# Five engine queues reordered up to the second layer of a fused cross-attention kernel, and two buffers moved in SBUF

## What was changed

All five lists are made anew up to about the start of the second layer; behind it they are the same but for a few steps at the seam. In the load queue o 0 now stands ahead of k 5 and k 6, o 2 ahead of k 6, q 4 and v 4, and o 1 ahead of v 5; k 4 stands behind q 1 and v 2, and k 5 behind q 2, q 3, v 3 and o 0. Five low parts (k 3, o 2, k 6, q 5, k 7) go from GpSimd to VectorE. The work of each engine is otherwise the same. Three spaces in SBUF move the keys' buffers (kT) and what follows them by 96 bytes, and pT and cT by 288 bytes; cTs moves by 512 bytes.

```diff
 ORDER = {
     "tensor": """
-        fill 9, l0_keys, context, fill 4, l0_queries 0, l0_values, l0_queries 1, k 0, l0_scores 0,
-        l0_scores 1, k 1, k 2, k 3, l0_transposes 0, l0_transposes 1, k 4, l0_out 0, l0_out 1, k 5,
-        k 6, k 7, norm_out 0 0, norm_out 0 1, v 0, v 1, q 0, q 1, v 2, scores 0, q 2, scores 1, q 3,
-        v 3, k 8, scores 2, transposes 0, v 4, scores 3, k 9, q 4, transposes 1, values 0, q 5, v 5,
-        v 6, q 6, scores 4, transposes 2, q 7, k 10, values 1, transposes 3, scores 5, v 7, values
-        2, outputs 0, outputs 1, transposes 4, scores 6, values 3, v 8, v 9, transposes 5, scores 7,
-        outputs 2, values 4, outputs 3, values 5, transposes 6, k 11, values 6, transposes 7,
...
+        fill 9, l0_keys, context, l0_queries 0, l0_values, fill 4, l0_queries 1, l0_scores 0, k 0, k
+        1, l0_scores 1, k 2, k 3, l0_transposes 0, l0_transposes 1, k 4, l0_out 0, l0_out 1, k 5, k
+        6, k 7, norm_out 0 0, norm_out 0 1, v 0, v 1, q 0, q 1, v 2, scores 0, q 2, scores 1, q 3, v
+        3, k 8, scores 2, transposes 0, k 9, v 4, values 0, transposes 1, scores 3, q 4, q 5, v 5, v
+        6, q 6, transposes 2, scores 4, values 1, q 7, k 10, transposes 3, values 2, scores 5, v 7,
+        v 8, outputs 0, transposes 4, values 3, scores 6, outputs 1, transposes 5, scores 7, values
+        4, v 9, outputs 2, outputs 3, transposes 6, values 5, k 11, outputs 4, values 6, transposes
+        7, outputs 5, values 7, v 10, outputs 6, outputs 7, norm_out 1 0, k 12, k 13, norm_out 1 1,
...
     "scalar": """
...
-        norm_hi 0 1, split_hi v 1, split_hi q 1, split_hi k 4, split_hi v 2, exps 0, exps 1,
-        split_hi q 2, split_hi k 5, norm 0, split_hi v 3, exps 2, k 8, transposes 0, norm 1,
-        split_hi q 3, k 9, norm 2, transposes 1, split_hi o 0, exps 3, split_hi o 2, split_hi k 6,
-        split_hi q 4, split_hi v 4, transposes 2, norm 3, exps 4, transposes 3, ctx_hi 0, ctx_hi 1,
-        exps 5, norm 4, norm 5, split_hi o 1, transposes 4, k 10, split_hi v 5, exps 6, ctx_hi 2,
-        split_hi q 5, split_hi o 3, ctx_hi 3, exps 7, transposes 5, norm 6, ctx_hi 4, norm 7,
-        transposes 6, split_hi k 7, ctx_hi 5, transposes 7, split_hi o 4, ctx_hi 6, ctx_hi 7, k 11,
...
+        norm_hi 0 1, split_hi v 1, split_hi q 1, split_hi v 2, exps 0, split_hi k 4, exps 1,
+        split_hi q 2, norm 0, k 8, exps 2, transposes 0, norm 1, k 9, split_hi q 3, split_hi v 3,
+        transposes 1, split_hi k 5, ctx_hi 0, norm 2, split_hi o 0, split_hi o 2, exps 3, split_hi k
+        6, norm 3, transposes 2, exps 4, split_hi q 4, k 10, transposes 3, split_hi v 4, norm 4,
+        exps 5, ctx_hi 1, split_hi o 1, ctx_hi 2, transposes 4, norm 5, exps 6, transposes 5, ctx_hi
+        3, split_hi o 3, split_hi v 5, exps 7, norm 6, split_hi q 5, transposes 6, ctx_hi 4, norm 7,
+        ctx_hi 5, transposes 7, k 11, ctx_hi 6, ctx_hi 7, split_hi k 7, split_hi o 4, k 12, norm_hi
...
     "vector": """
-        l0_keys, context, split_lo first 0, l0_queries 0, l0_queries 1, split_lo first 1, l0_max 0,
-        l0_max 1, split_lo k 1, l0_norm 0, l0_norm 1, split_lo k 2, l0_out 0, l0_out 1, stats 0 0,
-        stats 0 1, xn 0 0, xn 0 1, split_lo v 0, norm_out 0 0, norm_out 0 1, v 0, norm_lo 0 0,
-        norm_lo 0 1, v 1, q 0, q 1, max 0, v 2, max 1, q 2, recip 0, q 3, split_lo k 4, split_lo v
-        2, v 3, max 2, v 4, recip 1, recip 2, split_lo q 2, q 4, max 3, q 5, v 5, values 0, v 6, q
-        6, max 4, recip 3, q 7, values 1, max 5, ctx_lo 0, recip 4, ctx_lo 1, recip 5, split_lo v 4,
-        v 7, split_lo q 4, values 2, max 6, values 3, ctx_lo 2, max 7, ctx_lo 3, recip 6, recip 7,
-        values 4, v 8, ctx_lo 4, values 5, v 9, values 6, ctx_lo 5, ctx_lo 6, values 7, ctx_lo 7,
-        add 0 0, stats 1 0, v 10, xn 1 0, add 0 1, stats 1 1, norm_out 1 0, xn 1 1, norm_lo 1 0,
...
+        l0_keys, l0_queries 0, context, split_lo first 0, l0_max 0, split_lo first 1, l0_queries 1,
+        split_lo k 1, l0_max 1, l0_norm 0, l0_norm 1, split_lo k 2, split_lo k 3, l0_out 0, stats 0
+        0, l0_out 1, stats 0 1, xn 0 0, xn 0 1, split_lo v 0, norm_out 0 0, norm_out 0 1, v 0,
+        norm_lo 0 0, norm_lo 0 1, v 1, q 0, q 1, max 0, v 2, split_lo v 2, q 2, max 1, q 3, split_lo
+        k 4, recip 0, v 3, max 2, split_lo q 2, recip 1, values 0, v 4, q 4, recip 2, q 5, v 5, max
+        3, recip 3, q 6, v 6, max 4, values 1, q 7, split_lo q 4, ctx_lo 0, recip 4, split_lo v 4,
+        max 5, values 2, split_lo k 6, recip 5, ctx_lo 1, split_lo o 2, max 6, v 7, values 3, ctx_lo
+        2, ctx_lo 3, values 4, recip 6, max 7, v 8, recip 7, v 9, values 5, ctx_lo 4, ctx_lo 5,
+        values 6, split_lo q 5, ctx_lo 6, values 7, add 0 0, stats 1 0, v 10, ctx_lo 7, xn 1 0, add
+        0 1, stats 1 1, norm_out 1 0, xn 1 1, split_lo k 7, norm_out 1 1, v 11, norm_lo 1 0, norm_lo
...
     "gpsimd": """
-        rows, split_lo k 3, key_column 0, bq, key_column 1, rstd 0 0, rstd 0 1, split_lo q 0,
-        split_lo v 1, key_column 2, key_column 3, split_lo q 1, key_column 4, key_column 5, split_lo
-        k 5, key_column 6, split_lo v 3, split_lo q 3, split_lo o 0, split_lo o 2, split_lo k 6,
-        split_lo o 1, residual_bias 0 0, residual_bias 0 1, split_lo q 5, split_lo o 3, split_lo v
-        5, split_lo k 7, key_column 7, rstd 1 0, residual_bias 1 0, rstd 1 1, split_lo v 6, split_lo
-        q 6, split_lo o 6, split_lo v 7, split_lo o 5, split_lo o 7, split_lo v 8, residual_bias 1
-        1, rstd 2 0, rstd 2 1, split_lo v 9, residual_bias 2 0, residual_bias 2 1""",
+        rows, key_column 0, rstd 0 0, bq, key_column 1, rstd 0 1, split_lo q 0, split_lo v 1,
+        split_lo q 1, key_column 2, split_lo v 3, split_lo q 3, split_lo k 5, split_lo o 0,
+        key_column 3, split_lo o 1, key_column 4, split_lo o 3, split_lo v 5, residual_bias 0 0,
+        rstd 1 0, residual_bias 0 1, key_column 5, rstd 1 1, split_lo v 6, split_lo q 6,
+        residual_bias 1 0, key_column 6, split_lo o 6, key_column 7, split_lo v 7, split_lo o 5,
+        split_lo o 7, split_lo v 8, residual_bias 1 1, rstd 2 0, rstd 2 1, split_lo v 9,
+        residual_bias 2 0, residual_bias 2 1""",
     "sync": """
-        l0w, rows, first, load k 0, load k 1, store_rows, prm, load k 2, load k 3, load v 0, row 0,
-        load q 0, load v 1, load k 4, load q 1, load v 2, row 1, load k 5, load q 2, load q 3, load
-        v 3, row 2, load k 6, load o 0, load v 4, load q 4, row 3, load o 2, load o 3, load v 5,
-        load o 1, load q 5, row 4, row 5, bo, load o 6, load q 6, load k 7, row 6, load o 4, load v
+        l0w, rows, first, load k 0, load k 1, store_rows, load k 2, prm, load k 3, load v 0, load q
+        0, row 0, load v 1, row 1, load q 1, load v 2, load k 4, load q 2, load q 3, row 2, load v
+        3, load o 0, load k 5, load o 2, load k 6, row 3, load q 4, load v 4, load o 3, load o 1,
+        load v 5, row 4, row 5, load q 5, bo, load o 6, load q 6, load k 7, row 6, load o 4, load v
         6, load v 7, load q 7, row 7, load o 5, load o 7, load v 9, load v 8, fc1w""",
 }
 
@@ -209,12 +209,14 @@
         nmax0, rsum0, rinv0 = sb("l0_nmax", [P, B, C]), sb("l0_rsum", [P, B, C]), sb("l0_rinv", [P, B, C])
 
         QT = sb("qT", [P, QUERIES, HG, R])
+        sb("space_before_kT", [P, 24])
         KT = sb("kT", [P, KEYS, HG, B, TS])
         V = sb("v", [P, VALUES, B, HG * K])
         prob = sb("prob", [P, 2, HG, TS])
+        sb("space_before_pT", [P, 48])
         pT = sb("pT", [P, 2, GC])
         cT = sb("cT", [P, 2, GC])
-        sb("space_before_cTs", [P, 24])
+        sb("space_before_cTs", [P, 80])
         cTs = hi_lo("cTs", [P, 2, GC])
         zeros = cT[:, 0, 0:P]
         nmax, rsum, rinv = sb("nmax", [P, 2, 2, 2]), sb("rsum", [P, 2, HG]), sb("rinv", [P, 2, HG])
```

More of the change, by code:

```diff
@@ new lines @@
+        4, v 9, outputs 2, outputs 3, transposes 6, values 5, k 11, outputs 4, values 6, transposes
+        7, outputs 5, values 7, v 10, outputs 6, outputs 7, norm_out 1 0, k 12, k 13, norm_out 1 1,
+        v 11, k 14, q 8, q 9, q 10, scores 8, k 15, q 11, scores 9, q 12, transposes 8, scores 10, q
+        13, v 12, transposes 9, scores 11, values 8, q 14, q 15, values 9, transposes 10, scores 12,
+        v 13, values 10, scores 13, transposes 11, outputs 8, values 11, transposes 12, outputs 9,
@@ L92 @@
+        scores 14, v 14, outputs 10, scores 15, values 12, transposes 13, outputs 11, values 13,
+        transposes 14, v 15, outputs 12, values 14, transposes 15, outputs 13, values 15, outputs
+        14, norm_out 2 0, outputs 15, fc1 0 0, fc1 0 1, norm_out 2 1, fc2 0 0 0, fc2 0 0 1, fc1 1 0,
+        fc1 1 1, fc2 0 1 0, fc2 0 1 1, fc2 1 0 0, fc2 1 0 1, fc2 1 1 0, fc2 1 1 1""",
     "scalar": """
-        l0_keys, context, split_hi first 0, l0_queries 0, l0_queries 1, split_hi first 1, l0_values,
@@ L94 @@
-        k 0, split_hi k 1, l0_exps 0, k 1, l0_exps 1, split_hi k 2, k 2, split_hi k 3, l0_transposes
```

(38 more changed lines are left out.)

## The computation

```python
# per core: x, context: (2, 128, 256) fp32
# layer 0: a small attention over the 256 columns of x and context
q = einsum('bcn,dc->bnd', x, Wq) + bq          # d = 16
k = einsum('bcn,dc->bdn', ctx, Wk) + bk[:, None]
v = einsum('bcn,dc->bdn', ctx, Wv) + bv[:, None]
attn = softmax(einsum('bnd,bdm->bnm', q, k), axis=2)
x = einsum('bcm,bnm->bcn', v, attn) + x
# twice: cross attention with 16 heads of 128, and one bias key and value
for wq, bq, wk, bk, wv, bv, wo, bo, bias_k, bias_v in two_layers:
    h = layer_norm(x) * scale + offset
    qh = (h @ wq + bq).reshape(b, 128, 16, 128)
    kh = concat([(ctx @ wk + bk).reshape(b, 128, 16, 128), bias_k], axis=1)
    vh = concat([(ctx @ wv + bv).reshape(b, 128, 16, 128), bias_v], axis=1)
    weights = softmax(einsum('bqhk,bthk->bhqt', qh, kh) / sqrt(128))
    x = x + einsum('bhqt,bthk->bqhk', weights, vh).reshape(b, 128, 2048) @ wo + bo
# a feed-forward block, 256 -> 1024 -> 256
x = x + gelu(layer_norm(x) @ w_fc1 + b_fc1) @ w_fc2 + b_fc2
```

## Where the time went without the edit

| what | us |
|---|---|
| time, runs of the kernel before | 158.62, 162.23, 179.77 |
| time of the profiled execution | 158.87 |
| span of its slowest core (core 1) | 157.1 |
| spans of all eight cores | 154.5 to 157.1 |
| TensorE matmuls busy | 151.3 (96%) |
| ScalarE busy | 114.4 (73%) |
| VectorE busy | 99.8 (64%) |
| GpSimd busy | 69.9 (44%) |
| weight loads and other DMA | 22.69 MB, mean 144 GB/s |

### One profiled run, no edit

How to read it: one execution, slowest core, us unless ns; L and a number is a source line. 1 busy time by engine, 2 the same in 40 slices (tenths; PEclk the granted TensorE clock), 3 DMA queues, 4 the chain that set the end, 5 groups by cost and what they waited for, 6 DMA issues and landing times.

```text
span 157.1 us, 3326 instructions; the slowest of 8 cores (154.5 to 157.1 us)
## 1 busy us (share of the span) xinstructions
PE 151.3 (96%) x1180; PEld 144.9 (92%) x1180; DVE 99.8 (64%) x199; ACT 114.4 (73%) x314; POOL 69.9 (44%) x54
## 2 busy tenths in 40 slices
PE   7799999999999979999999999999999999999993
PEld 7599998999998968989999999999999999999992
DVE  0089478659654635847867763479746656767991
ACT  3179948739996499999982175989989898645430
POOL 1300466941799290097990414970500076011900
PEclk9999999999999999999999999999999999999999
DMA  4889999750899704987249100029300002500001
GB/s 99 204 265 295 303 313 319 291 198 12 247 238 281 234 5 86 398 210 278 61 101 382 64 0 4 0 69 344 127 0 2 4 2 54 213 0 4 0 4 67
DMA packets 7928, 22.69 MB, mean 144 GB/s; under 512 B 832, under 2 KB 2368, under 8 KB 7784
## 3 DMA queue, kind: packets, MB, share of 16 engines
q1 hardware_dynamic: 7368, 21.95, 44.8%
q10 hardware_dynamic: 544, 0.52, 1.4%
HBM read 22.15 MB, written 0.33 MB: 143 GB/s over the span
## 4 chain that ended last, share of the span: by engine, by line
PE 81%; DMA 9%; DVE 3%; ACT 3%; issue 2%; ACTq 0%; DVEq 0%
PE bank L431 21%; PE bank L584 14%; PE bank L419 12%; PE bank L550 8%; PE bank L574 8%; DMA raw<-w_all 6%; PE bank L611 5%; PE bank L561 4%; PE bank L619 4%; DMA cin<-ctx_in 3%; DVE wk_lo L300 1%; PE bank L525 1%; PE bank L532 1%; DVE l_nmax L763 1%; ACT prob L709 1%
## 5 line engine op out<-in xcount | busy, mean ns | idle before, releaser
L300 POOL TENSOR_TENSOR wo_lo<-raw,wo_hi 128x1024 fp32r<-128x1024 f32 x7 | 17.2, 2454 | 29.7 <-ACT wo_hi L648 29.7
L702 ACT ACTIVATE prob<-bank,nmax 128x129 f32<-128x129 f32 x64 | 22.8, 377 | 5.0 <-DVE nmax L837 5.0
L709 ACT ACTIVATE prob<-prob,rinv 128x128 f32<-128x128 f32 x64 | 20.2, 411 | 0.0
L300 POOL TENSOR_TENSOR wv_lo<-raw,wv_hi 128x1024 fp32r<-128x1024 f32 x7 | 17.3, 2464 | 6.1 <-ACT wv_hi L648 6.1
L829 DVE SCALAR_TENSOR_TENSOR qT<-bank,bq_scaled 128x512 f32<-128x512 f32 x16 | 11.0, 690 | 11.1 <-PE bank L431 11.1
L837 DVE TENSOR_REDUCE nmax<-bank 128x2 f32<-128x258 f32 x32 | 13.0, 422 | 7.9 <-PE bank L550 7.6
L550 PE MATMUL bank<-kT,qT 128*128 128x129 f32 x128 | 17.2, 276 | 0.1
L574 PE MATMUL bank<-pT,v 128*128 128x128 f32 x128 | 16.9, 275 | 0.0
L853 DVE TENSOR_TENSOR cT<-bank,params 128x512 f32<-128x512 f32 x16 | 11.0, 688 | 8.6 <-PE bank L574 8.5
L550 PEld LDWEIGHTS bank<-kT,qT 128*128 128x128 f32 x128 | 15.9, 191 | 0.6 <-issue 0.3
L300 POOL TENSOR_TENSOR wk_lo<-raw,wk_hi 128x1024 fp32r<-128x1024 f32 x4 | 10.3, 2587 | 13.5 <-ACT wk_hi L648 13.5
(11 more groups left out here) (103 smaller groups left out, 376.0 us busy)
## 6 DMA issues: line engine op xcount, KB each, us to landing
raw<-w_all SPq DMA_DIRECT2D x33, 512.0 KB, 6.9
bv_less_bias_v<-bv_less_bias_v_rows SPq DMA_DIRECT2D x8, 256.0 KB, 7.5
v<-fc_in SPq DMA_DIRECT2D x1, 1024.0 KB, 5.1
raw<-w_all SPq DMA_DIRECT2D x2, 256.0 KB, 6.6
bo_rows<-bo_all SPq DMA_DIRECT2D x1, 384.0 KB, 7.8
cin<-ctx_in ACTq DMA_DIRECT2D x1, 256.0 KB, 5.1
x<-x_in ACTq DMA_DIRECT2D x1, 256.0 KB, 5.7
out<-x SPq DMA_DIRECT2D x2, 128.0 KB, 1.8
```

The lines of the kernel that those rows point to most:

```text
L300: eng.tensor_tensor(w_lo, src, w_hi.bitcast(f32), ALU.subtract).then_inc(lo_count((kind, n))[0], 1)
L702: last = act.activation(prob[:, u % 2, h, :], score_ps[half][:, j * TS:(j + 1) * TS], ACT.Exp, bias=nmax[:, u % 2, half, j:j + 1], accum_o ...
L709: last = act.activation(prob[:, u % 2, h, 0:P], prob[:, u % 2, h, 0:P], ACT.Copy, scale=rinv[:, u % 2, h:h + 1])
```

## Expected

TensorE was taken to bound the kernel where the change acts. The profiled execution's 158.9 us, less 1.0 us of recovered idle and nothing counted for moved buffers, gave 157.9 us, with a range of 156.2 to 159.9 us.

## Timing with the edit

New time over old: 0.9904, so faster.

The changed kernel takes 157.62 us (median of 20 runs, 156.59 to 159.37) against 159.22 us before (20 runs). The ratio is 0.9904, with a 95% interval of 0.9881 to 0.9926: faster by 1.0%, about 1.5 us. Every ratio, and every count of core spans but those of the fifth and sixth experiments, leaves out executions with cores at a lower granted clock or a time over 1.5% above the kernel's fastest; in those two experiments most executions had cores at a granted clock of 0.83, and all single cores at 0.997 or more are counted.

The account below looks back on a forecast made before the run.

Parts of the forecast that it names:

- TensorE as the limit: On the slowest core TensorE is busy nearly throughout (35.00 of 35.00 us last); the reorder removes no matmul.
- the gap of 50 to 60 us: TensorE idle for 1.24 us between 50 and 60 us on the slowest core, the only idle time to win.
- the 1.66 us: Most that could be won on the slowest core: 1.24 us idle plus 0.42 us hidden in slower scores behind it.
- Late weights as its cause: The 50 to 60 us gap was put down to late weights, with a weight load of 9.02 us.
- the chain's rows: Weight load of 9.02 us, high parts of q and v on ScalarE (1.04 and 0.95 us), next attention step.
- The cap of 1.4 us: Core 4, at 155.7 us against the slowest core's 157.1, would then set the end, capping the win at 1.4 us.
- About 1.0 us of it: Expected gain out of the capped 1.4 us, taken off the profiled execution's 158.9 us.
- the discount: Gain cut from 1.4 to about 1.0 us: same bytes, same queue, so pulling one piece forward pushes another back.
- The moved buffers at nothing to a few tenths: New buffer addresses win nothing to a few tenths: clean scores already take 0.89 us for eight instructions.
- The way to a slower end: Late k and q pieces behind output weights open a 3 to 4 us gap, about 162.5 us; slower by over 2%: 0.07.

Follow-up runs that it names:

- the fifth and sixth experiments: Fifth: changed lists with norm_lo 1 0 ahead of v 11, buffers at old addresses; sixth: changed kernel unaltered, beside it. Neither gave a usable ratio.

## Looking back

### Why the prediction was right, and which of its steps were off

The forecast was 157.9 us and no change beyond 2%; the kernel took 157.62 us, ratio 0.9904 (0.9881 to 0.9926). The time came out closer than the step: the forecast took 1.0 us off the 158.87 us of one execution, while the kernel before had a median of 159.22 us beside the result, and the gain was 1.5 us.

The main cause of the gain: in the kernel before, ScalarE works its list in order and stood in front of the rounding of a piece of output weights (o 2) until it landed (3.40 us of idle on the slowest core, 0.28 us on the fastest). The softmax normalization queued behind it came too late for TensorE, which idled for 1.11 us in that one wait near 58 us on the slowest core. With that load moved two places forward, in exchange for a load of value weights (v 4), and nothing else changed, the kernel took 0.991 of the time before (0.9875 to 0.9945), as much as the change gained.

- **TensorE as the limit, and the gap of 50 to 60 us as the only thing to win: right, but the 1.66 us were no upper bound.** It was said that the reorder removes no matmul and can only win 1.24 us of idle and 0.42 us hidden in busy rows, 1.66 us at most. After the change no core idles there. From the first scores to just before the matmuls of the first layer-2 normalization TensorE took 57.38 us before on the slowest core, core 1; in the changed kernel it takes 54.05 us there, to which 1.38 us must be added for a key projection (k 12) that moved behind the marker. That is 55.43 us, so 1.95 us went on that core, 0.3 us more than the 1.66 counted. On the four cores whose ScalarE stood for less than 1 us in front of o 2 it was 55.5 us before, so 0.1 us went there.
- **Late weights as its cause: right, but the forecast named only the chain's rows, not the mechanism.** A wait for one piece, first used at 79.89 us, stood in ScalarE's list ahead of work that did not need it. The piece landed at 49.6 us on one core and at 53.3 us on another; the first cost nothing.
- **The cap of 1.4 us, because core 4 at 155.7 us would set the end: mis-sized.** That span held some of the same delay, and the 0.42 us that the forecast counted on core 1 were on core 4 too: its scores at 58.41 us took 1.31 us where those of undelayed cores took 0.89, and it needed 55.88 us in the stretch above against 55.5 us, with no idle time to show it. With the gap gone, and the new stall named below too, the slowest core's median went from 156.90 to 155.20 us, 1.7 us. One profile of before was read as if each core had a fixed span; over 22 runs 70 of 176 core spans were 156 us or more, 61 of them on cores 1, 3, 5 and 7, and every run had one.
- **About 1.0 us of it, since pulling one piece forward pushes another back: too small by 0.5 us, and the discount had the wrong reason.** The measured gain is 1.5 us. No load that was pushed back delayed TensorE in the profiled execution. The one new delay came from another place: VectorE's low part of the layer-2 activations, which started about 1.0 us ahead of a low part on GpSimd before and now starts within a tenth of a microsecond of it, because the new list puts an addition for v ahead of it. Where GpSimd is first, the 0.42 us operation takes 2.60 us and TensorE idles for 1.44 us until 94.45 us. With the first of the two low-part steps moved ahead of that addition, so that the second starts 0.40 us ahead of GpSimd, none of 48 core spans was 156 us or more. The time was 0.9886 (0.984 to 0.9932) of before, which the interval does not tell from 0.9904: that the stall makes cores slow is shown, and how much of the kernel's time it takes is not.
- **The moved buffers at nothing to a few tenths: right.** With the addresses alone the ratio was 0.9989 (0.9959 to 1.0019). With the reordered lists, that one step moved on VectorE and the old addresses the median core took 154.6 us, the same as with the new ones.
- **The way to a slower end, a gap of 3 to 4 us from pushed-back k and q pieces: did not happen.** The DMA engines were busy for 0.22 to 0.34 of the time from 42 to 50 us, and no core's TensorE idled between 14.4 us and the stall near 93 us.

On the stall between the two engines, the sequence in the rows comes first: GpSimd starts at 91.74 us and ends at 94.11 us, VectorE's operation starts at 91.8 us and ends at 94.4 us. The Trainium skill, page "SBUF — State Buffer", section "SBUF: two separate sides", has a shared port pair that is locked for a whole instruction by whichever of the two starts first, and a VectorE operation with two SBUF inputs against a GpSimd operation that reads SBUF is among the cases. This trace agrees: 2.60 us against 0.42 us, both operations reading two SBUF buffers each. The addition for q, which reads PSUM, took its usual 0.69 us on a core where it ran from 93.16 us, in the middle of GpSimd's operation (91.39 to 94.02 us).

What stays open: why the changed kernel had 15 of 160 core spans of 156 us or more in one session and 18 of 45 in another. And the changed lists with the buffers at their old addresses gave 0.9947 (0.9912 to 0.9983), with 10 of 80 such spans; that those were the same stall is inferred, since the one profile of that kernel has the two operations starting together on all eight cores, but GpSimd's as the one held on each (2.64 to 2.67 us).

### What to carry to other kernels

Where an engine works a fixed list, look for the wait that ends late and ask what stands behind it that does not need it: exchanging two loads won as much as making five lists anew. The same exchange shows the limit of such a fix: on one core the piece that was put back came so late that ScalarE stood for 1.97 us in front of it. When cores run the same program and differ in span, count the spans over all runs before taking one profile's second slowest core as a floor. Two engines whose operations start within a tenth of a microsecond of each other can fall either way from core to core; moving the critical one 0.40 us ahead left no such case in 48 core spans.

### What the runs showed of the hardware

A short VectorE operation can be held for the length of a GpSimd one (2.60 us for 0.42), while with VectorE first GpSimd's took only 0.26 us longer (2.63 against 2.37 us). The landing of the same 512 KB piece differed by 3.7 us between cores of one execution: 49.6 to 53.3 us for issues at 43.7 and 44.2 us.
